# Attention block on eight cores: x normalised before the projections, values copied by ScalarE, the first scores ahead of the branch

## The edit

ScalarE and VectorE now normalise x itself (gain and offset), round it and split it; q, k and v weights are rounded and split once, unscaled, and no longer loaded again for the second image. The biases of q and k are the given ones, and one small `bias` job makes the output bias. Values are copied out of PSUM by ScalarE. The squares of the first two parts go from GpSimd to ScalarE. Two `v` jobs enter the prologue, the first step's scores are made there ahead of the bound's branch, and the jobs are placed anew. At the end, one `out` job goes behind the last values, VectorE adds one tile less in the last section, and 6 filling products stand where 14 did. All four first loads of x are issued by SyncE. The core of the diff:

```diff
-KEEP_WARM = 14
+LAST_WARM = 6
-    return range(GPS_TILES, GPS_TILES + VEC_ADDED - (S == ALL_SECTIONS - 1))
+    return range(GPS_TILES, GPS_TILES + VEC_ADDED - 2 * (S == ALL_SECTIONS - 1))
 PROLOGUE = [
-    (6, ("mean",)), (7, ("var",)), (4, ("bias", "q", (0,), 1)), (0, ("q", 0, 0, 1)), (5, ("bias", "k", (0,), 1)),
-    (1, ("k", 0, 0, 1)), (2, ("k", 1, 0, 1)), (6, ("norm", "q", 0, 0, 1)), (7, ("norm", "k", 0, 0, 1)),
-    (3, ("q", 1, 0, 1)), (4, ("norm", "k", 1, 0, 1)), (5, ("norm", "q", 1, 0, 1)), (7, ("bias", "qk", (1,), 1)),
-    (6, ("bound", 0, 1)),
+    (6, ("mean",)), (7, ("var",)), (0, ("q", 0, 0, 1)), (1, ("k", 0, 0, 1)), (6, ("norm", "q", 0, 0, 1)),
+    (2, ("k", 1, 0, 1)), (7, ("norm", "k", 0, 0, 1)), (3, ("q", 1, 0, 1)), (5, ("norm", "k", 1, 0, 1)),
+    (0, ("v", 0, 1)), (6, ("norm", "q", 1, 0, 1)), (4, ("v", 1, 1)), (7, ("bound", 0, 1)),
 ]
 FIRST_JOBS = [                                  # (step, bank, job)
-    (0, 6, ("v", 0, 0)), (1, 7, ("v", 1, 0)), (2, 6, ("v", 2, 0)), (3, 6, ("q", 0, 1, 0)), (4, 7, ("v", 3, 0)),
...
-    (15, 7, ("bias", "qk", (0, 1), 1)),
+    (0, 6, ("v", 2, 0)), (1, 7, ("v", 3, 0)), (2, 7, ("bias",)), (3, 6, ("q", 0, 1, 0)), (5, 6, ("k", 0, 1, 0)),
...
+    (29, 6, ("v", 2, 1)), (31, 6, ("v", 3, 1)),
 ]
 SECOND_JOBS = [
-    (1, 6, ("v", 2, 0)), (2, 7, ("sums", 0)), (3, 6, ("v", 3, 0)), (4, 7, ("vbias",)), (5, 6, ("q", 0, 1, 0)),
-    (6, 7, ("obias",)), (7, 6, ("k", 0, 1, 0)), (7, 7, ("norm", "q", 0, 1, 0)), (9, 6, ("k", 1, 1, 0)),
...
-    (29, 6, ("out", 0, 0, 0)), (31, 6, ("out", 1, 0, 0)),
+    (1, 6, ("q", 0, 1, 0)), (2, 7, ("sums", 0)), (3, 6, ("k", 0, 1, 0)), (3, 7, ("norm", "q", 0, 1, 0)),
...
+    (26, 7, ("sums", 3)), (29, 6, ("out", 0, 0, 0)),
 ]
-STATS_STEPS, AGGREGATE_STEP, RSTD_STEP, GAINS_STEP = (4, 5, 6, 7), 8, 13, 14
-X_STEPS, WEIGHT_STEPS = (8, 9, 10, 11), {15: "q", 16: "k", 23: "v"}
-DECISIONS = {15: (1, 0), 29: (0, 1)}
+STATS_STEPS, AGGREGATE_STEP, RSTD_STEP, GAINS_STEP, X_STEPS = (3, 4, 5, 6), 7, 11, 12, (13, 14, 15, 16)
+DECISIONS = [{15: (1, 0), 29: (0, 1)}, {13: (1, 0)}]
# ScalarE
+                act.wait_ge(offset_ready, b + 1)
-                nc.scalar.activation(xh[:, t, hs], xs[:, b, t, hs], ACT.Identity).then_inc(x_rounded, 1)
+                nc.scalar.activation(xh[:, t, hs], xs[:, b, t, hs], ACT.Identity, bias=gn[:, OFFSET, t:t + 1],
+                                     scale=gn[:, GAIN, t:t + 1]).then_inc(x_rounded, 1)
-            def round_weight(b, n):
-                for t in range(CT):
-                    nc.scalar.activation(wh[n][:, t, :], raw_weight(b, n)[:, t, :], ACT.Identity,
-                                         scale=gn[:, GAIN, t:t + 1]).then_inc(weights_rounded, 1)
+            def round_weight(n):
+                act.wait_ge(w_loaded[n], 16)
+                nc.scalar.activation(wh[n][:, :, :], raw[n], ACT.Identity)\
+                    .then_inc(wo_rounded if n == "o" else weights_rounded, 1)
+            def copy_values(bd, job, p):
+                _, i, nxt = job
+                act.wait_ge(job_filled, bd.base + p + 1)
+                nc.scalar.activation(v[:, (bd.b + nxt) % 2, 2 * i:2 * i + 2, :],
+                                     banks[BANK[bd.base + p]].rearrange("p (m c) -> p m c", m=2),
+                                     ACT.Identity).then_inc(values_copied, 1)
+                    if T == 0:
+                        act.wait_ge(first_settled, 1)
# VectorE
+            def scale_x(b, i):
+                nc.vector.tensor_scalar(scaled[:, i % 2, :], xs[:, b, t, hs], gn[:, GAIN, t:t + 1],
+                                        gn[:, OFFSET, t:t + 1], ALU.mult, ALU.add).then_inc(x_scaled, 1)
-                nc.vector.tensor_tensor(xl[:, t, hs], xs[:, b, t, hs], xh[:, t, hs].bitcast(F32),
+                nc.vector.tensor_tensor(xl[:, t, hs], scaled[:, i % 2, :], xh[:, t, hs].bitcast(F32),
                                         ALU.subtract).then_inc(x_split, 1)
                 elif job[0] == "v":
-                    nc.vector.tensor_copy(v[:, (bd.b + nxt) % 2, 2 * i:2 * i + 2, :],
-                                          bank[:, :].rearrange("p (m c) -> p m c", m=2)).then_inc(job_drained, 1)
+                    dve.wait_ge(values_copied, values_number(bd.b + nxt, i))
+                    dve.wait_ge(job_drained, filled - 1)
+                    dve.sem_inc(job_drained, 1)
# TensorE
+            def products_of_first_step(e):
+                for j in range(2):
+                    ins = nc.tensor.matmul(st[e][:, j, :], ks[:, 0, 2 * e + j, 0:P], qs[:, 0, 2 * e + j, 0:HALF],
+                                           start=True, stop=True)
+                return ins
             for p, (_, job) in enumerate(PROLOGUE):
+                if job[0] == "bound":
+                    pe.wait_ge(stacked["q"][0][0], STACKED)
+                    pe.wait_ge(stacked["k"][0][0], STACKED)
+                    for e in range(2):
+                        pe.wait_ge(job_drained, Before.number(("v", 0, 1) if e == 0 else ("q", 1, 0, 1)))
+                        products_of_first_step(e).then_inc(scores_ready, 1)
                 fill(Before, job, p)
             row_maxima(0, 0, len(PROLOGUE))        # the branch; it now sets first_settled for ScalarE
-                    scores(bd, s, 0)
-                    scores(bd, s, 1)
+                    if T > 0:
+                        scores(bd, s, 0)
+                        scores(bd, s, 1)
# TensorE, after the last step
-            denominators(po[0], ALL_SECTIONS - 1).then_inc(job_filled, 1)
+            for T in range(MB * S + vector_tiles(S)[-1] + 1, last):
+                sums_of_tile(po[0], T, T == MB * S + vector_tiles(S)[-1] + 1, False)
+            pe.wait_ge(added_v, added(S))
+            sums_of(po[0], acc_v, False, False)
+            sums_of_tile(po[0], last, False, True).then_inc(job_filled, 1)
             values(last)
+            for g in range(CT):
+                ins = out_terms(banks[0], 1, g, slice(0, HALF), SPLIT_TERMS)
+            ins.then_inc(job_filled, 1)
-            warm_up(KEEP_WARM)
+            warm_up(LAST_WARM)
```

More of the change, by code:

```diff
@@ new lines @@
+    (9, 6, ("q", 1, 1, 0)), (9, 7, ("norm", "k", 1, 1, 0)), (10, 7, ("sums", 1)), (10, 6, ("var",)),
+    (11, 7, ("norm", "q", 1, 1, 0)), (13, 7, ("bound", 1, 0)), (17, 6, ("q", 0, 0, 1)), (18, 7, ("sums", 2)),
+    (19, 6, ("k", 0, 0, 1)), (19, 7, ("norm", "q", 0, 0, 1)), (21, 6, ("k", 1, 0, 1)),
+    (21, 7, ("norm", "k", 0, 0, 1)), (23, 6, ("q", 1, 0, 1)), (23, 7, ("norm", "k", 1, 0, 1)), (25, 6, ("v", 0, 1)),
+    (25, 7, ("norm", "q", 1, 0, 1)), (26, 7, ("sums", 3)), (27, 6, ("v", 1, 1)), (27, 7, ("bound", 0, 1)),
@@ L92 @@
+    (9, 6, ("out", 0, 0, 1)), (9, 7, ("norm", "q", 1, 1, 0)), (10, 7, ("sums", 1)), (11, 6, ("out", 1, 0, 1)),
+    (11, 7, ("bound", 1, 0)), (13, 6, ("out", 0, 1, 1)), (15, 6, ("out", 1, 1, 1)), (18, 7, ("sums", 2)),
+    (26, 7, ("sums", 3)), (29, 6, ("out", 0, 0, 0)),
 ]
 JOBS = [FIRST_JOBS, SECOND_JOBS]
-STATS_STEPS, AGGREGATE_STEP, RSTD_STEP, GAINS_STEP = (4, 5, 6, 7), 8, 13, 14
-X_STEPS, WEIGHT_STEPS = (8, 9, 10, 11), {15: "q", 16: "k", 23: "v"}
-DECISIONS = {15: (1, 0), 29: (0, 1)}
+STATS_STEPS, AGGREGATE_STEP, RSTD_STEP, GAINS_STEP, X_STEPS = (3, 4, 5, 6), 7, 11, 12, (13, 14, 15, 16)
@@ L117, in short @@
         pair = step - step % 2
-        return pair + MB * SECTIONS * self.b > 2 and not self.at(pair) and not self.at(pair + 1)
+        return not any(j[0] in ("q", "k", "v", "out") for i in range(2) for _, j in self.at(pair + i))
     def number(self, job):
@@ L135 @@
 STEP_JOBS = len(PROLOGUE) + sum(len(bd.jobs) for bd in BODIES)
-LAST_SUMS, LAST_OUT = STEP_JOBS + 1, [STEP_JOBS + 2 + t for t in range(CT)]
+LAST_SUMS, LATE_OUT, LAST_OUT = STEP_JOBS + 1, STEP_JOBS + 2, [STEP_JOBS + 3 + t for t in range(CT)]
 BANK = [bank for bank, _ in PROLOGUE] + [bank for bd in BODIES for _, bank, _ in bd.jobs]
@@ L150, in values_number @@
 def values_number(b, i):
-    if b and ("v", i, 1) in [j for _, _, j in BODIES[b - 1].jobs]:
-        return BODIES[b - 1].number(("v", i, 1))
-    return BODIES[b].number(("v", i, 0))
+    return MB // 2 * b + i + 1
 def group_number(bd, g, nxt):
@@ L205, in attention_block @@
         mv = sb("mv", [P, CT, 2])
-        gn = sb("gn", [P, 7, CT])
-        MEAN, SPREAD, VAR, RSTD, GAIN, TMP, POWER = range(7)
+        gn = sb("gn", [P, 8, CT])
+        MEAN, SPREAD, VAR, RSTD, GAIN, OFFSET, TMP, POWER = range(8)
         squares = sb("squares", [P, 2, HALF], BF16)
@@ L300, in store @@
                              xs[:, b, :, hs]).then_inc(out_stored, 16)
-            for h in range(NH):
+            for h, t in CHUNKS:
                 hs = slice(HALF * h, HALF * h + HALF)
[L304 to L309, removed]
+                sp.dma_start(xs[:, 0, t, hs], x[0, P * t:P * t + P, hs]).then_inc(x_first[t][h], 16)
+            for n, w in (("q", wqT), ("k", wkT), ("v", wvT), ("o", woT)):
```

(90 more changed lines are left out.)

177 lines of the change are left out of this document (65 added, 112 removed), and 5 rows, old and new, of tables (FIRST_JOBS, SECOND_JOBS).

## The program it belongs to

```python
xn = group_norm(x, gn_scale, gn_bias).reshape(B, C, N)     # 8 groups of 32 channels
q = einsum('oc,bcn->bon', wq, xn) + bq[None, :, None]      # k and v likewise
attn = einsum('bhcn,bhcm->bhnm', q, k) / sqrt(d)
attn = softmax(attn, axis=-1)
out = einsum('bhnm,bhcm->bhcn', attn, v).reshape(B, C, N)
out = einsum('oc,bcn->bon', wo, out) + bo[None, :, None]
return x + out.reshape(B, C, H, W)
```

## The kernel as it stood

| | before |
|---|---|
| median of 3 runs | 252.92 us (252.73 to 253.53) |
| the profiled execution's own time | 253.06 us |
| its span on the slowest core (core 3) | 251.3 us |
| spans of the other cores | 246.6 to 251.1 us |
| mean granted TensorE clock by core | 0.956 to 0.979 |
| PE busy | 219.6 us (87%) |
| DVE busy | 173.6 us (69%) |
| ACT busy | 162.7 us (65%) |
| POOL busy | 57.5 us (23%) |
| chain that ended last | PE 69%, DVE 14%, issue 6%, ACT 5%, DMA 3% |

### One profiled run, no edit

The page is one execution under the profiler, slowest core; times in us unless marked ns, Lnnn a source line. Parts: engine busy times, 40 slices in busy tenths (PEclk is TensorE's granted clock), DMA queues, the critical chain, the costliest instruction groups (busy, mean ns, idle before and its releaser), DMA issues.

```text
span 251.3 us, 3427 instructions; the slowest of 8 cores (246.6 to 251.3 us)
## 1 busy us (share of the span) xinstructions
PE 219.6 (87%) x1264; PEld 118.1 (47%) x1264; DVE 173.6 (69%) x224; ACT 162.7 (65%) x181; POOL 57.5 (23%) x32
## 2 busy tenths in 40 slices
PE   0279379999986999998998999999969999989992
PEld 0266366565433464553452555554535553335472
DVE  2664711799699933998599639945996189649852
ACT  3333336879974496999387756896936669957500
POOL 8312576000701016001600250015000700340000
PEclk9999759999997699999999999999997999999998
DMA  6506960134400005233000000333301103000022
GB/s 190 156 0 249 304 202 0 43 120 172 165 8 1 0 5 206 100 150 129 3 0 4 1 0 3 125 125 128 124 2 54 32 0 86 0 0 1 23 63 83
DMA packets 11348, 19.21 MB, mean 76 GB/s; under 512 B 1216, under 2 KB 3392, under 8 KB 11328
## 3 DMA queue, kind: packets, MB, share of 16 engines
q1 hardware_dynamic: 10896, 18.42, 21.3%
q10 hardware_dynamic: 432, 0.53, 0.8%
HBM read 4.27 MB, written 2.10 MB: 25 GB/s over the span
## 4 chain that ended last, share of the span: by engine, by line
PE 69%; DVE 14%; issue 6%; ACT 5%; DMA 3%; POOL 1%; DVEq 0%; SPq 0%; ACTq 0%; POOLq 0%
PE st L894 22%; PE po L907 19%; PE pj L758 8%; DVE acc_v L696 6%; PE pj L789 5%; PE pj L820 4%; ACT probs L491 4%; DMA xs<-x 3%; PE st L820 3%; DVE norms L654 2%; PE st L915 1%; PE pj L949 1%; PE po L789 1%; PE pj L851 1%; ACT part_h L413 1%
## 5 line engine op out<-in xcount | busy, mean ns | idle before, releaser
L491 ACT ACTIVATE probs<-st,neg_bound 128x1024 f32<-128x1024 f32 x128 | 135.7, 1116 | 56.2 <-PE st L894 53.8
L894 PE MATMUL st<-qs,ks 128*128 128x512 f32 x256 | 82.5, 439 | 6.7 <-ACT probs L491 3.9
L696 DVE TENSOR_TENSOR acc_v<-acc_v,probs 128x2048 f32<-128x2048 f32 x31 | 70.9, 2287 | 1.7 <-DVE acc_v L696 0.5
L383 POOL TENSOR_TENSOR acc_g<-probs 128x1024 f32<-128x1024 f32 x16 | 38.0, 2395 | 136.1 <-ACT probs L491 136.1
L894 PEld LDWEIGHTS st<-qs,ks 128*128 128x128 f32 x256 | 44.3, 195 | 46.3 <-ACT probs L491 30.2
L907 PE MATMUL po<-probs,v 128*32 128x512 f32 x512 | 64.5, 614 | 0.0
L907 PEld LDWEIGHTS po<-probs,v 128*32 128x32 f32 x512 | 13.0, 110 | 30.7 <-issue 29.4
L603 DVE STREAM_TRANSPOSE scratch<-pj 128x512 f32<-128x512 f32 x7 | 5.0, 718 | 20.1 <-PE pj L789 20.1
L696 DVE TENSOR_TENSOR acc_v<-acc_g,probs 128x2048 f32<-128x2048 f32 x8 | 18.3, 2284 | 0.0
L645 DVE COPY v<-pj 128x512 f32<-128x512 f32 x8 | 5.5, 690 | 15.3 <-PE pj L758 15.3
L639 DVE SCALAR_TENSOR_TENSOR part_l<-pj,bias,part_h 128x512 fp32r<-128x512 f32 x12 | 9.0, 747 | 8.8 <-ACT part_h L413 8.8
(11 more groups left out here) (142 smaller groups left out, 233.4 us busy)
## 6 DMA issues: line engine op xcount, KB each, us to landing
qs<-part_h SPq DMA_DIRECT2D x16, 256.0 KB, 2.5
ks<-part_h SPq DMA_DIRECT2D x12, 256.0 KB, 2.5
qs<-part_l SPq DMA_DIRECT2D x8, 256.0 KB, 2.5
ks<-part_l SPq DMA_DIRECT2D x6, 256.0 KB, 2.4
out<-xs SPq DMA_DIRECT2D x3, 512.0 KB, 3.3
ks<-oh SPq DMA_DIRECT2D x4, 256.0 KB, 2.6
xs<-x SPq DMA_DIRECT2D x1, 1024.0 KB, 8.4
xs<-x SPq DMA_DIRECT2D x2, 256.0 KB, 6.1
```

What stands on the lines that cost most here:

```text
L383: nc.gpsimd.tensor_tensor(acc_g[:, hs, :], probs[:, (T - 1) % RING, hs, :], probs[:, T % RING, hs, :], ALU.add).then_inc(added_g, 1)
L491: nc.scalar.activation(probs[:, T % RING, 2 * h:2 * h + 2, :], st[h][:, :, :], ACT.Exp, bias=neg_bound[:, g:g + 1], scale=SCALE).then_inc( ...
L696: nc.vector.tensor_tensor(acc_v[:, :, :], before[:, :, :], probs[:, T % RING, :, :], ALU.add).then_inc(added_v, 1)
L894: ins = nc.tensor.matmul(st[e][:, j, :], ks[:, g, 2 * e + j, P * m:P * m + P], qs[:, g, 2 * e + j, HALF * h:HALF * h + HALF], start=True, ...
```

## On the chip

Faster: a run takes 4.9% less time than it did.

| | before | after |
|---|---|---|
| median of 4 runs each | 253.09 us (252.73 to 253.53) | 240.76 us (240.64 to 241.02) |
| ratio after / before | | 0.951 (95% interval 0.949 to 0.953) |
| span of the slowest core | 251.3 us (core 3) | 238.8 us (core 2) |
| median of the eight cores' mean granted TensorE clock | 0.963 | 0.986 |
| busy PE, DVE, ACT on the slowest core | 219.6, 173.6, 162.7 us | 211.0, 169.0, 166.7 us |

The kernel became 12.3 us faster. The forecast was 246.1 us with a range down to 241.5 us, so the gain was 5.5 us larger than forecast and fell just outside. In some executions one die ran at a lower granted clock and the time was 2 to 6% longer; all times and ratios in this document are of the other executions.

A forecast was written before the change was run, and what follows sets the result against it. TensorE, 87% busy, was taken as the limit in nearly all steps. Start 3 us, value jobs 2.3, small products 2 and end 0.5, less 1 for ScalarE, made about 6.8 us less: 246.1 us, range 241.5 to 250.5.

The forecast's parts named there:

- two value jobs: Steps: two value jobs go into the prologue's gaps, priced at 2.56 us and 1.4 us; about 2.3 us won.
- small bias products: Steps: 16 small products (1.68 us) and as many for value and output bias go, less four new; 2 us of 2.9.
- 1 us for ScalarE: Steps: ScalarE gains eight copies, nearly as full as TensorE in pairs with q or k jobs; 1 us taken back.
- the start: Before the first exponential: some 2 us from scores made ahead, net 1 us from the projections' chain; 3 us in all.
- the end: Tail: eight filling products go (1.8 us), one more tile in TensorE's sums (0.9 us), output job paid there; net 0.5 us.
- its way to slower: ScalarE limits around copies and second image's normalising (5 us), new half clock (4 us), no start gain; about 255 us, chance 0.08.
- first scores made ahead of the branch: Start: scores (2.04 us at half clock) no longer follow the 1.77 us branch; some 2 us go.
- a shorter chain to the bound: Start: bias products leave the projections' chain, scaling and splitting x enters at about 0.7 us a tile; net gain 1 us.
- its own rule: Steps: two thirds to three quarters of what leaves TensorE counts, as exponentials put a 4.5 us floor under step pairs.

## Review

### Why the kernel became 12.3 us faster, and the prediction said 6.8

The direction was right, the size was not. The forecast was 246.1 us (241.5 to 250.5), the time 240.76 us.

**The main cause, and the step that failed.** The gain has two parts. With only the second image's jobs put back at their old steps, the same products in all, the kernel took 244.9 us: 8.6 us of the gain were still there, and 3.8 us were gone. Those 3.8 us come from where the jobs stand. In the kernel before, TensorE stood before the small product of the second image's second bound for 2.27 us, because its operand, an instruction of 0.17 us on VectorE, was behind two additions of 2.3 us each; and since the bound came late, the branch on it held the exponentials and then TensorE once more (1.22 us, read on the two cores that kept the full clock). That section of eight steps took 28.2 us and now takes 24.2, a third of the gain, with TensorE idle for 0.2 us.

The forecast priced the steps by the products that leave TensorE: 2.3 us for two value jobs, 2 us for small bias products, less 1 us for ScalarE, with 3 us for the start and 0.5 us for the end. It gave the new places of the second image's jobs no term at all, and this is the step that failed: they are worth 3.8 us. Without them the gain would have been 8.6 us against the 6.8 forecast, inside the range. That the rest comes so near is in part luck: the terms for the start and the small products were too large, and a shorter time at half clock in the first image (1.6 us) and a shorter fourth section (1.5 us) had no term.

**Shown by runs.** With the old places the gap of 2.26 us was back before the same product, and the section took 28.0 us again (ratio 0.966 against 0.951). With only the new places given to the kernel before, it gained just 0.6 us (252.58 us): the section with the bound lost its gap and fell to 24.3 us, but a small bias product in the section ahead of it found its bank held by a norm job behind VectorE's additions, and that section grew by 3.5 us. With small products put back into the kernel after, 16 of one column in three jobs, it was 4.5 us slower, nearly all of it in that same section, though the products themselves take 3.5 us. Half of them cost nothing visible, because they ran while TensorE waited at the first image's branch. So the small bias jobs and the new places belong together: the places are worth 0.6 us with these jobs there, and about 4 us with them gone. The normalising of x itself is what made them go.

**What the half clock was worth.** Its price depends on what TensorE had to do next. In the run with the small products, some cores kept the full clock after a gap of 1.7 us and took 27.4 us for the section; the others fell to half (1.2 of 2.4 GHz) for 3.4 us and took 28.9. There 3.4 us at half clock cost 1.6 us. The same price shows in the kernel before in the first image's second section: the two cores with 3.4 us at half clock took 27.5 us, the six with 6.8 us about 29.1. But in the section of the second image's bound the two cores at full clock took 28.1 us and the six at half clock 28.2: there the half clock only filled the wait for the branch. With a block of value products moved in the first image of the kernel before, six cores kept the full clock in that section, and it took 28.1 us again. Past the first 40 us, six of eight cores had 10.2 us at half clock before; after, seven have 3.4 and one has none. By these pairs of cores the 6.8 us that went are worth about 1.7 us, all but 0.1 of it in the first image. The forecast named another stretch at half clock only as its way to slower, and did not ask which of the existing ones would go. The Trainium skill (TensorE: Matmul & The Clock Gate, Terms) puts the penalty at the throttled time times one minus the ratio of the clocks, an estimate of 1.7 us for 3.4. The trace agrees with 1.6 us where ready products followed, and not where a wait did (0.1 us).

**The first image.** Its two middle sections gave 2.3 us net. About 1.6 us of it is the second 3.4 us at half clock that is gone. TensorE's idle time there did not fall: the kernel after has a gap of 2.0 to 2.1 us at the branch and one of up to 2.4 us earlier, before a small product of the statistics, and the low clock follows one of them on seven cores. In the kernel before, a block of value products moved ahead of the bound, and the bound one step later, made these two sections 1.2 us shorter (the kernel as a whole gained 1.1 us, 251.58 us): the gap shrank from 1.8 to 0.6 us, and another of 1.2 us stood at the branch behind it. The rest of the 2.3 us was not isolated.

**Work that left the steps.** That products which leave the steps are paid in part was right. Counted in sections of eight steps, two output jobs that left the seventh gave 1.8 us there (only 1.0 in the kernel before with the new places alone). Two value jobs that came into the fourth cost about 1.1 us, as the run with the old places shows. That run also has the fourth section 1.5 us shorter than the kernel before (22.6 against 24.1), which no run isolates; before, TensorE waited there for 0.7 us for a part of a value weight from VectorE, and this wait is gone. The last section gave 1.5 us: about 0.8 of it came with the rule that puts one block of values in each step of a pair without a projection (the run with that rule in the kernel before), and the rest fits the output job that went behind the last step, but was not isolated. The first section gave 1.3 us, where the forecast had 2.3 for two value jobs. Of the 2 us for small bias products, those at the end of the first image's second section stood beside the branch, where as many put back cost nothing; those of the second image are worth at most about 1.3 us at the old places. Here the forecast also did not keep its own rule: two thirds to three quarters of its two value jobs (2.56 and 1.4 us) would be 2.6 to 3.0 us, not 2.3.

**The start.** The forecast was 3 us; the first exponential came 1.3 us earlier on the median core. The forecast had 2 us for first scores made ahead of the branch. It was 1.3: before, the exponential followed the bound by 3.08 us and now by 1.79, since it had waited for two of the four score products and not for all 2.04 us of them. The other 1 us, for a shorter chain to the bound, did not come: the bound is known at 30.3 us on the median core in both kernels. With x on two queues again the kernel took 240.02 us, about 0.7 us less with overlapping intervals, so that is the most that x behind one queue can have cost.

**The copies.** The forecast took back 1 us for the eight copies and the normalising on ScalarE. With the copies back on VectorE the kernel was slower, not faster, by 0.5 to 1.0 us, just clear of the noise. So the copies cost nothing on ScalarE, and the sign of this term is not borne out.

**The end.** Forecast -0.5 us, with an output job put behind the last step. Behind the last exponential nothing was won (14.2 us against 14.0), as 1.8 us less of filling products were met by that job and one more tile of sums.

What stays open: no kernel ran with the rest of the change and both the old places and the small products, so the parts are not known to add up, and the first section, the fourth and the rest of the first image's middle are argued from the traces only.

### What to carry to other kernels

A busy share near 90% does not make removed products the measure of a gain. Look in the timeline for the few idle stretches on the limiting engine, and for each ask which in-order queue the operand or the freed bank is behind; a product of 0.6 us there can hold up microseconds of ready work. A small job is priced by the queue that must free its bank, and moving it, or another job on its bank, can be worth more than its own time, or as easily cost that. Before you price a stretch at half clock, look for a core of the same run that kept the full clock: where the next thing is a wait, the stretch may have cost nothing.

### What the runs showed of the hardware

- A gap of 1.7 to 2.3 us on an otherwise busy TensorE was often followed, within about 2 us, by a granted clock of one half for 3.4 us, but not always. After 1.7 us three of eight cores kept the full clock in the run with the small products. After 2.27 us two of eight did in the kernel before, and six of eight in the run with the value products moved. The Trainium skill (TensorE: Matmul & The Clock Gate, Part 1) says that the moment of the change is not tied to the kernel's start and that the same kernel shows different cold stretches from run to run; the cores of one run differ here in the same way.
- 3.4 us at half clock cost 1.6 us where ready products followed, and 0.1 us where TensorE would have waited anyway.
- VectorE's order is its program's: `by_head`, 0.17 us long, ran 6.2 us after the additions ahead of it had begun (180.82 to 186.98 us). The Trainium skill (TensorE: Matmul & The Clock Gate, Architectural detail) calls VectorE and ScalarE strictly first in, first out, and no trace here shows otherwise.
- The same instruction took 2.24 us where it began just after an addition on GpSimd, and ended 0.02 us after that addition did (168.14 and 168.12 us). So VectorE's busy time can hold time in which it waits for GpSimd.
